# Attention softmax denominators: four probability tiles are added by VectorE alone, and TensorE accumulates the quads' sums in PSUM

## The chip, the core and the metric

The kernel runs on one core of one Trainium2 chip, in float32 (some matmul operands are stored as rounded float32, "fp32r"). The metric is the device time of one execution in microseconds (us). The kernel before takes 2178.01 us, the median of 3 runs (2177.9 to 2178.18). Two times that differ by more than about 0.2% (4.4 us) can be told apart.

## What is computed

A residual block of four stages on 2048 tokens of 512 channels: attention, a gated feed-forward layer, a state-space layer, and the same feed-forward layer again. The change is in the first. Cut to what matters:

```python
# x: (1, 2048, 512); 16 query heads, 4 key/value heads, head size 32
q = rope(rms_norm(x @ q_kernel)); k = rope(rms_norm(x @ k_kernel)); v = x @ v_kernel
logits  = jnp.einsum('btkgh,bskh->bkgts', q * 32 ** -0.5, k)
probs   = jax.nn.softmax(logits, axis=-1)
encoded = jnp.einsum('bkgts,bskh->btkgh', probs, v)
x = x + encoded @ out_kernel
```

No mask is applied, and the exponentials are taken without subtracting a maximum, so a softmax is: exp, a product of exp with v, a sum of exp over the keys (the denominator), and a division at the end.

## The kernel before

`build_attention` goes over the 2048 queries in 4 blocks (`b`) of 512. In a block there are 64 steps (`n`): 4 groups `g` (one key/value head with its 4 query heads) times 16 key tiles `s` of 128 keys. One step is:

- TensorE, `logits(b, n, half)`, twice: for two query heads each, keys by queries, into one of three PSUM slots (`at_slot`, 128x1024; L704).
- ScalarE: exp of each slot into half of a probability tile `probs` of 128x2048 (L573). `probs` is a ring of 4 such tiles, so the exp of step n waits until step n-4 has been used by everyone (the waits at L568 to L570).
- TensorE, `values(b, n-2)`: four matmuls of 32 output rows, one per query head, side by side in the four column groups of the array, accumulated over the 16 key tiles in `at_pv` (L715). Each float32 matmul shows as two in the trace.
- VectorE and GpSimd, `add_step` (L476 to L488): both add the tile of the step to the running sum `sums` of the group. VectorE has columns 0 to 1279, GpSimd columns 1280 to 2047. There are 15 additions per group on each (the first takes two tiles).

Once per group, at step s = 3 of the next group, TensorE multiplies the finished sum with ones (`denominators`, L726), which adds over the 128 partitions and leaves the denominators in `at_den`. VectorE then inverts them (`invert`, s = 3, L616), multiplies (`encode`, s = 5, L622), and splits the product for the output projection (`enc_low`, s = 9, L626; ScalarE does the other half of the split, L541). VectorE also prepares the next group's queries at s = 1 (`rows_q`: two casts, L606, and two subtractions, L610), which TensorE transposes in two parts at s = 6 and s = 8 (`turn_q`, L692), and ScalarE copies out (L562). The output projection of the block before (`project`, L739, 24 matmuls each) stands in front of the logits of steps 12 and 14.

Each engine runs its instructions in the order in which they are written, so a wait holds up all that stands behind it on that engine.

Of the kernel before, what the change touches and what calls it, by code (L numbers as in the profile page):

```python
# [13 lines left out]
F32 = mybir.dt.float32  # L14
F32R = mybir.dt.float32r
ALU = mybir.AluOpType
# [335 lines left out]
def build_attention(nc, new_sem, x_in, x_out, w_out, ident, q_all, k_stack, v_all, x_next, neg_half):  # L352
# [20 lines left out]
    DVE_COLS = 1280  # L373
# [19 lines left out]
    with ExitStack() as ctx:  # L393
# [35 lines left out]
        pool_added = sem("pool_added")  # L429
# [29 lines left out]
        def adds(b, n):  # L459


            return b * (KV_HEADS * (STEPS - 1)) + (n // STEPS) * (STEPS - 1) + max(n % STEPS, 1) + PRIME
# [12 lines left out]

        def add_step(engine, b, n, cols, added):  # L476

            s, acc = n % STEPS, sums[n // STEPS % 2]
            if s == 0:
                return  # L480
            engine.wait_ge(exp_done, exps(b, n, 1))
            if s == 1:
                engine.wait_ge(den_done, KV_HEADS * b + n // STEPS - 1 + PRIME)
                first = probs[:, (n - 1) % RING, cols]
            else:
                engine.wait_ge(added, adds(b, n - 1))
                first = acc[:, cols]
            engine.tensor_tensor(acc[:, cols], first, probs[:, n % RING, cols], ALU.add).then_inc(added, 1)  # L488

        with nc.Block() as block:  # L490
# [18 lines left out]
            @block.gpsimd  # L509
            def _(pool):  # L510
                pool.sem_inc(pool_added, PRIME)
                cols = slice(DVE_COLS, WIDE)
                with pool.Fori(0, BLOCKS) as b:
                    for n in range(N):
                        add_step(pool, b, n, cols, pool_added)
                        if n in WO_AT:
                            g = WO_AT.index(n)
                            with pool.If(b < 1):
                                pool.wait_ge(wo_hi_made, 1)
                                pool.tensor_tensor(wo_lo[:, g, :], wo_raw[:, g, :], wo_hi[:, g, :].bitcast(F32),  # L520
                                                   ALU.subtract).then_inc(wo_split, 1)
                        if n == N - 6:
                            with pool.If(b > BLOCKS - 2):
                                pool.wait_ge(veps_made, 1)
                                pool.tensor_tensor(rstd[:, :], veps[:, :], neg_half[:, 0:J],
                                                   ALU.pow).then_inc(rstd_made, 1)

            @block.scalar
            def _(act):
# [23 lines left out]
                with act.Fori(0, BLOCKS) as b:  # L553
                    for n in range(N):
# [9 lines left out]
                        for half in range(2):  # L564
                            act.wait_ge(qk_done, b * (2 * N) + 2 * n + half + 1)
                            if half == 0:
                                m = n - RING
                                act.wait_ge(pv_done, b * N + m + 1 + PRIME)  # L568
                                for added in (dve_added, pool_added):
                                    act.wait_ge(added, adds(b, m) if m >= 0 else adds(b - 1, m + N))  # L570
                            i = place["exp", n, half]
                            wide = probs[:, n % RING, half * 2 * BLOCK:(half + 1) * 2 * BLOCK]
                            act.activation(wide, slots[i % 3][:, :, :].rearrange("p h t -> p (h t)"),  # L573
                                           ACT.Exp, scale=SCALE).then_inc(exp_done, 1)
# [20 lines left out]
            def _(dve):  # L595
# [3 lines left out]

                def rows_q(b, g, unit):  # L600
# [13 lines left out]
                def invert(b, g):  # L614
                    dve.wait_ge(den_done, b * KV_HEADS + g + 1 + PRIME)
                    dve.reciprocal(inverse[:, :], den[:, :]).then_inc(inverted, 1)  # L616
# [37 lines left out]
                with dve.Fori(0, BLOCKS) as b:  # L654
                    for n in range(N):
                        g, s = divmod(n, STEPS)
                        add_step(dve, b, n, slice(0, DVE_COLS), dve_added)
# [6 lines left out]
                        for at, do in ((3, invert), (5, encode), (9, enc_low)):  # L664
                            if s == at:
                                if g:
                                    do(b, g - 1)
                                else:
                                    with dve.If(b > 0):
                                        do(b - 1, KV_HEADS - 1)  # L670
# [14 lines left out]
            def _(pe):  # L685
# [34 lines left out]
                def denominators(b, g):  # L720

                    for added in (dve_added, pool_added):
                        pe.wait_ge(added, adds(b, (g + 1) * STEPS - 1))
                    pe.wait_ge(inverted, b * KV_HEADS + g + PRIME)
                    for h in range(GROUP):
                        last = pe.matmul(den[h * HEAD:(h + 1) * HEAD, :], ones[:, :],  # L726
                                         sums[g % 2][:, h * BLOCK:(h + 1) * BLOCK], start=True, stop=True,
                                         tile_position=(0, h * HEAD))
# [19 lines left out]
                with pe.Fori(0, BLOCKS) as b:  # L748
                    for n in range(N):
# [19 lines left out]
                        logits(b, n, 1)  # L769
                        if s == 3:  # L770
                            if g:
                                denominators(b, g - 1)
                            else:
                                with pe.If(b > 0):
                                    denominators(b - 1, KV_HEADS - 1)
# [7 lines left out]
                denominators(last, KV_HEADS - 1)  # L783
# [1433 lines left out]
```

## Time and profile before

| | |
|---|---|
| median of 3 runs | 2178.01 us |
| span of the profiled execution, first to last instruction | 2171.0 us |
| median less that span | 7.0 us |
| attention steps, from the first logits to the last exp | 122 to 978 us of the span |
| feed-forward, state-space, feed-forward | from about 1007 us on |

The time of the profiled execution itself is not recorded apart from its span; the 7.0 us above are taken as what lies around the span.

In the profile "busy" is the share of time in which an engine executes; PE is TensorE, PEld its weight loads, DVE VectorE, ACT ScalarE and POOL GpSimd. Behind the busy time of a group of instructions stands the idle time of its engine just before them, with the instruction that ended that idle time. A row of the timeline merges neighbouring instructions of one kind; "x8" behind it is their number.

### The profile page before, as it was taken

How to read it: one execution, taken by the hardware profiler on the slowest of the kernel's cores; microseconds unless marked ns; L12 is line 12 of the kernel's file. 1: busy time of each engine (PE TensorE's matmuls, PEld its weight loads, DVE VectorE, ACT ScalarE, POOL GpSimd, SP SyncE). 2: the span in 40 equal slices, each digit the busy share in tenths (PEclk: the TensorE clock that was granted, in tenths of full speed). 3: DMA queues.
4: the chain of work that ended last, by engine and by line, in shares of the span. 5: the costliest groups of instructions: out<-in, count | busy, mean ns of one | idle time of the engine just before them, and what ended most of it. 6: DMA issues, size and time to landing. Idle time of an engine off the chain costs nothing. (4 is left out here: it accounts for less than half of the span.)

```text
span 2171.0 us, 28077 instructions
## 1 busy us (share of the span) xinstructions
PE 1852.9 (85%) x9036; PEld 1202.7 (55%) x9036; DVE 1559.7 (72%) x1779; ACT 1023.9 (47%) x1369; POOL 1101.9 (51%) x578
## 2 busy tenths in 40 slices
PE   7877778887887778777999994798988989899998
PEld 5732223332333333335878883567666676678886
DVE  6879998899989998995344435977778777634442
ACT  4566665666566656662322224444434444253221
POOL 5667876777677767773411104470642615462110
PEclk9989989999898989898999996899999999889999
DMA  2110000100010001003211014101000010052110
GB/s 89 29 40 1 1 1 1 39 1 1 1 39 0 1 1 59 0 1 133 90 59 40 18 59 134 38 20 39 10 24 24 19 39 10 18 191 73 58 38 21
DMA packets 36504, 79.35 MB, mean 37 GB/s; under 512 B 3376, under 2 KB 3504, under 8 KB 36272
## 3 DMA queue, kind: packets, MB, share of 16 engines
q1 hardware_dynamic: 36400, 78.00, 10.6%
q8 instruction: 61, 1.00, 0.2%
q14 instruction: 43, 0.35, 0.1%
HBM read 61.21 MB, written 16.78 MB: 36 GB/s over the span
## 5 line engine op out<-in xcount | busy, mean ns | idle before, releaser
L488 POOL TENSOR_TENSOR at_sums<-at_sums,at_probs 128x768 f32<-128x768 f32 x224 | 587.4, 2622 | 206.7 <-ACT at_probs L573 194.0
L573 ACT ACTIVATE at_probs<-at_slot 128x1024 f32<-128x1024 f32 x512 | 497.5, 1027 | 156.8 <-PE at_slot L704 99.6
L488 DVE TENSOR_TENSOR at_sums<-at_sums,at_probs 128x1280 f32<-128x1280 f32 x224 | 508.9, 2272 | 53.2 <-ACT at_probs L573 49.1
L704 PE MATMUL at_slot<-at_q_stack,k_stack 128*128 128x512 f32 x1024 | 352.5, 455 | 85.9 <-ACT at_q_stack L562 67.0
L704 PEld LDWEIGHTS at_slot<-at_q_stack,k_stack 128*128 128x128 f32 x1024 | 178.3, 202 | 368.7 <-ACT at_probs L573 232.6
L715 PE MATMUL at_pv<-at_probs,v_all 128*32 128x512 f32 x2048 | 296.7, 654 | 0.1
L1106 PE MATMUL f_gu_ps<-f_u_hi,f_gu_hi 128*128 128x512 f32 x704 | 282.6, 401 | 10.1 <-issue 7.4
L1106 PE MATMUL f_gu_ps<-f_u_lo,f_gu_hi 128*128 128x512 f32 x704 | 282.0, 401 | 0.0
L1034 DVE SCALAR_TENSOR_TENSOR f_h<-f_gu_ps,f_scale,f_act_g 128x512 f32<-128x512 f32 x88 | 66.0, 750 | 216.7 <-ACT f_act_g L975 216.6
L975 ACT ACTIVATE f_act_g<-f_gu_ps,f_scale 128x512 f32<-128x512 f32 x88 | 60.6, 688 | 237.7 <-PE f_gu_ps L1106 237.5
L1467 POOL TENSOR_TENSOR ss_spread_lo<-ss_upto,ss_la_lo 128x512 fp32r<-128x512 f32 x64 | 88.9, 1389 | 149.9 <-PE ss_seg L1955 77.8
L1106 PEld LDWEIGHTS f_gu_ps<-f_u_hi,f_gu_hi 128*128 128x128 f32 x704 | 135.0, 192 | 44.3 <-issue 9.9
L1106 PEld LDWEIGHTS f_gu_ps<-f_u_lo,f_gu_hi 128*128 128x128 f32 x704 | 134.9, 192 | 32.7
L1123 PE MATMUL f_acc<-f_dn_hi,f_h_hi 128*128 128x512 f32 x352 | 139.6, 396 | 0.0
L1123 PE MATMUL f_acc<-f_dn_hi,f_h_lo 128*128 128x512 f32 x352 | 139.2, 395 | 0.0
L1038 DVE TENSOR_TENSOR f_h_lo<-f_h,f_h_hi 128x512 fp32r<-128x512 f32 x88 | 64.1, 729 | 95.4 <-ACT f_h_hi L980 95.4
L932 POOL TENSOR_TENSOR f_rstd<-f_veps,neg_half 128x4 f32<-128x4 f32 x7 | 7.1, 1015 | 235.1 <-DVE f_veps L1007 235.0
L980 ACT ACTIVATE f_h_hi<-f_h 128x512 fp32r<-128x512 f32 x88 | 55.6, 632 | 128.7 <-PE f_acc L1123 85.2
L692 PE MATMUL at_slot<-ident,at_q_rows 128*128 128x128 f32 x272 | 45.9, 325 | 73.3 <-DVE at_q_rows L610 73.3
L939 POOL TENSOR_TENSOR f_y<-f_y,f_u 128x512 f32<-128x512 f32 x28 | 35.1, 1288 | 143.1 <-DVE f_u L1059 143.1
L945 POOL TENSOR_TENSOR f_gu_lo<-f_stage,f_gu_hi 128x1024 fp32r<-128x1024 f32 x22 | 53.3, 2422 | 100.1 <-ACT f_gu_hi L967 100.1
L1608 ACT ACTIVATE ss_mix<-ss_seg 128x512 f32<-128x512 f32 x64 | 36.7, 597 | 142.3 <-PE ss_inside L1993 88.2
(230 smaller groups left out, 3521.5 us busy)
## 6 DMA issues: line engine op xcount, KB each, us to landing
f_stage<-w_ffn SPq DMA_DIRECT2D x22, 512.0 KB, 3.7
f_stage<-w_ffn SPq DMA_DIRECT2D x22, 256.0 KB, 4.0
qkv_x<-x SPq DMA_DIRECT2D x16, 256.0 KB, 2.7
at_y<-x SPq DMA_DIRECT2D x4, 1024.0 KB, 5.4
x_next<-x_after_attention SPq DMA_DIRECT2D x4, 1024.0 KB, 7.9
f_y<-x_after_attention SPq DMA_DIRECT2D x4, 1024.0 KB, 5.6
x_next<-x_after_ffn SPq DMA_DIRECT2D x4, 1024.0 KB, 6.6
ss_res<-x_after_ffn SPq DMA_DIRECT2D x16, 256.0 KB, 2.6
```

Of the source, the lines that this page charges most:

```text
L488: engine.tensor_tensor(acc[:, cols], first, probs[:, n % RING, cols], ALU.add).then_inc(added, 1)
L573: act.activation(wide, slots[i % 3][:, :, :].rearrange("p h t -> p (h t)"), ACT.Exp, scale=SCALE).then_inc(exp_done, 1)
L704: last = pe.matmul(slots[i % 3][:, h, :], k_stack[:, g, s * P:(s + 1) * P], q_stack[g % 2][:, 2 * half + h, :], start=True, stop=True)
L715: last = pe.matmul(pv[h * HEAD:(h + 1) * HEAD, :], v_all[:, s, g * HEAD:(g + 1) * HEAD], probs[:, n % RING, h * BLOCK:(h + 1) * BLOCK], st ...
L945: pool.tensor_tensor(gu_lo[:, i].rearrange("p k n -> p (k n)"), raw[:, 0:GU], gu_hi[:, i].rearrange("p k n -> p (k n)").bitcast(F32), ALU. ...
L975: act.activation(act_g[:, :], gu_ps[:, slot(i), 0, :], ACT.Silu, scale=scale[:, 0, i:i + 1]).then_inc(silu_done, 1)
L980: act.activation(h_hi[:, i % 2, :], h[:, :], ACT.Copy).then_inc(hhi_made, 1)
L1034: dve.scalar_tensor_tensor(out=h[:, :], in0=gu_ps[:, slot(i), 1, :], scalar=scale[:, 1, i:i + 1], in1=act_g[:, :], op0=ALU.mult, op1=ALU.m ...
L1038: dve.tensor_tensor(h_lo[:, i % 2, :], h[:, :], h_hi[:, i % 2, :].bitcast(F32), ALU.subtract).then_inc(h_split, 1)
L1106: last = pe.matmul(gu_ps[:, slot(i), half, :], w[:, i, k, cols], v[:, k, :], start=(parts == "hi" and k == 0 and n == 0), stop=(parts == ( ...
L1123: last = pe.matmul(acc[:, j, :], a[:, i % 2, cols], w[:, i, :], start=(i == 0 and n == 0), stop=(i == I_TILES - 1 and n == len(terms) - 1))
L1467: last = pool.tensor_tensor(dst[:, :, :], upto[:, :].unsqueeze(1).to_broadcast([P, PART, P]), log[:, q, p * PART:(p + 1) * PART].bitcast(F ...
```

## The change

GpSimd no longer adds. VectorE adds whole tiles (2048 columns), but only inside quads of four steps: three additions per quad, into two alternating `sums` tiles. TensorE multiplies each quad's sum with ones, and the four quads of a group are accumulated in `at_den` (`start` at the first, `stop` at the last). `denominators` of a quad stands one quad later, at the quad's last step, between `values` and the second `logits` (before: once per group, behind the second `logits` of s = 3). `invert` moves from s = 3 to s = 4. GpSimd keeps the split of the output weights (now at the start of the stage, not spread over steps 20 to 36 of the first block) and a small power.

```diff
-    DVE_COLS = 1280
+    QUAD = 4
+    QUADS = N // QUAD
+    ADDS = QUAD - 1
...
-            return b * (KV_HEADS * (STEPS - 1)) + (n // STEPS) * (STEPS - 1) + max(n % STEPS, 1) + PRIME
+            return b * (QUADS * ADDS) + (n // QUAD) * ADDS + max(n % QUAD, 1) + PRIME
...
             @block.gpsimd
             def _(pool):
-                pool.sem_inc(pool_added, PRIME)
-                cols = slice(DVE_COLS, WIDE)
-                with pool.Fori(0, BLOCKS) as b:
-                    for n in range(N):
-                        add_step(pool, b, n, cols, pool_added)
...
+                pool.wait_ge(wo_hi_made, 1)
+                for g in range(KV_HEADS):
+                    pool.tensor_tensor(wo_lo[:, g, :], wo_raw[:, g, :], wo_hi[:, g, :].bitcast(F32),
+                                       ALU.subtract).then_inc(wo_split, 1)
+                pool.wait_ge(veps_made, 1)
+                pool.tensor_tensor(rstd[:, :], veps[:, :], neg_half[:, 0:J], ALU.pow).then_inc(rstd_made, 1)
...
-                                for added in (dve_added, pool_added):
-                                    act.wait_ge(added, adds(b, m) if m >= 0 else adds(b - 1, m + N))
+                                act.wait_ge(dve_added, adds(b, m) if m >= 0 else adds(b - 1, m + N))
...
+                def add_step(b, n):
+
+                    if n % QUAD == 0:
+                        return
+                    acc = sums[n // QUAD % 2]
+                    dve.wait_ge(exp_done, exps(b, n, 1))
+                    if n % QUAD == 1:
+                        dve.wait_ge(den_done, b * QUADS + n // QUAD - 1 + PRIME)
+                        first = probs[:, (n - 1) % RING, :]
+                    else:
+                        dve.wait_ge(dve_added, adds(b, n - 1))
+                        first = acc[:, :]
+                    dve.tensor_tensor(acc[:, :], first, probs[:, n % RING, :], ALU.add).then_inc(dve_added, 1)
...
                 def invert(b, g):
-                    dve.wait_ge(den_done, b * KV_HEADS + g + 1 + PRIME)
+                    dve.wait_ge(den_done, b * QUADS + (g + 1) * STEPS // QUAD + PRIME)
...
-                        add_step(dve, b, n, slice(0, DVE_COLS), dve_added)
+                        add_step(b, n)
...
-                        for at, do in ((3, invert), (5, encode), (9, enc_low)):
+                        for at, do in ((4, invert), (5, encode), (9, enc_low)):
...
-                def denominators(b, g):
-
-                    for added in (dve_added, pool_added):
-                        pe.wait_ge(added, adds(b, (g + 1) * STEPS - 1))
-                    pe.wait_ge(inverted, b * KV_HEADS + g + PRIME)
+                def denominators(b, i):
+
+                    g, first = i * QUAD // STEPS, i * QUAD % STEPS == 0
+                    pe.wait_ge(dve_added, adds(b, i * QUAD + QUAD - 1))
+                    if first:
+                        pe.wait_ge(inverted, b * KV_HEADS + g + PRIME)
                     for h in range(GROUP):
                         last = pe.matmul(den[h * HEAD:(h + 1) * HEAD, :], ones[:, :],
-                                         sums[g % 2][:, h * BLOCK:(h + 1) * BLOCK], start=True, stop=True,
-                                         tile_position=(0, h * HEAD))
+                                         sums[i % 2][:, h * BLOCK:(h + 1) * BLOCK], start=first,
+                                         stop=((i + 1) * QUAD % STEPS == 0), tile_position=(0, h * HEAD))
...
-                        logits(b, n, 1)
-                        if s == 3:
-                            if g:
-                                denominators(b, g - 1)
+                        if n % QUAD == QUAD - 1:
+                            i = n // QUAD - 1
+                            if i >= 0:
+                                denominators(b, i)
                             else:
                                 with pe.If(b > 0):
-                                    denominators(b - 1, KV_HEADS - 1)
+                                    denominators(b - 1, QUADS - 1)
+                        logits(b, n, 1)
```

TensorE in the kernel before, at step s = 3 of the second group (`at_slot` is a slot of logits, `at_pv` the values, `at_den` the denominators):

```order
L704 MATMUL at_slot0<-at_q_stack1,k_stack 128x512 [waits at_exp_done]
L704 MATMUL at_slot0<-at_q_stack1,k_stack 128x512
L715 MATMUL at_pv<-at_probs,v_all 32x512 [waits at_exp_done]
L715 MATMUL at_pv<-at_probs,v_all 32x512 x3
L470 REGISTER_ALU
L704 MATMUL at_slot1<-at_q_stack1,k_stack 128x512 [waits at_exp_done]
L704 MATMUL at_slot1<-at_q_stack1,k_stack 128x512
L723 ISA
L726 MATMUL at_den<-at_sums0,at_ones 32x512 [waits at_inverted,at_pool_added,at_dve_added]
L726 MATMUL at_den<-at_sums0,at_ones 32x512 x3
```

The same step in the changed kernel, where rows of this form (without `at_inverted` in three of four) come at every fourth step:

```order
L694 MATMUL at_slot0<-at_q_stack1,k_stack 128x512 [waits at_exp_done]
L694 MATMUL at_slot0<-at_q_stack1,k_stack 128x512
L705 MATMUL at_pv<-at_probs,v_all 32x512 [waits at_exp_done]
L705 MATMUL at_pv<-at_probs,v_all 32x512 x3
L713 REGISTER_ALU
L717 MATMUL at_den<-at_sums1,at_ones 32x512 [waits at_dve_added]
L717 MATMUL at_den<-at_sums1,at_ones 32x512 x3
L471 REGISTER_ALU
L694 MATMUL at_slot1<-at_q_stack1,k_stack 128x512 [waits at_exp_done]
L694 MATMUL at_slot1<-at_q_stack1,k_stack 128x512
```

The denominators have moved ahead of the second logits of the step, so that half a step's logits stand behind their wait.

VectorE in the kernel before, at the turn from one group to the next (`at_sums` is the running sum, `at_q_rows` the next group's queries):

```order
L488 TENSOR_TENSOR at_sums0<-at_sums0,at_probs 128x1280 [waits at_dve_added]
L481 REGISTER_ALU
L486 REGISTER_ALU [waits at_exp_done]
L488 TENSOR_TENSOR at_sums0<-at_sums0,at_probs 128x1280 [waits at_dve_added]
L481 REGISTER_ALU
L488 TENSOR_TENSOR at_sums1<-at_probs 128x1280 [waits at_den_done,at_exp_done]
L604 REGISTER_ALU
L606 ISA [waits at_q_turned]
L606 COPY at_q_rows<-q_all 128x16x32 x2
L610 TENSOR_TENSOR at_q_rows<-q_all,at_q_rows 128x16x32 [waits at_qhi_made]
```

The same place in the changed kernel:

```order
L586 REGISTER_ALU [waits at_exp_done]
L588 TENSOR_TENSOR at_sums1<-at_sums1,at_probs 128x2048 [waits at_dve_added]
L581 REGISTER_ALU
L583 REGISTER_ALU [waits at_exp_done]
L588 TENSOR_TENSOR at_sums0<-at_probs 128x2048 [waits at_den_done]
L594 REGISTER_ALU
L596 ISA [waits at_q_turned]
L596 COPY at_q_rows<-q_all 128x16x32 x2
L600 TENSOR_TENSOR at_q_rows<-q_all,at_q_rows 128x16x32 [waits at_qhi_made]
```

The additions are wider and no longer stand at every step; the first of each quad takes two tiles and waits for the denominators of the quad before the last. The order of the other work on VectorE is kept, but for the inversion.

## Rows read from the trace of the kernel before

**Rows 1.** The page: busy time of each engine, granted TensorE clock in 40 slices.
```profile
PE 1852.9 (85%) x9036; PEld 1202.7 (55%) x9036; DVE 1559.7 (72%) x1779; ACT 1023.9 (47%) x1369; POOL 1101.9 (51%) x578
...
PEclk9989989999898989898999996899999999889999
```

**Rows 2.** Busy time by stretch: start:end, length, engines (instructions), granted clock, DMA.
```profile
122.00:978.00 856.00, 691.42 (x3580) 283.70 (x3584) 781.92 (x367) 544.79 (x575) 638.98 (x243) 0.91 0.03 9
...
510.00:531.00 21.00, 17.18 (x86) 7.33 (x84) 18.68 (x11) 12.30 (x14) 10.60 (x4) 0.82 0.00 1
531.00:541.00 10.00, 9.54 (x54) 3.62 (x50) 9.93 (x4) 9.07 (x10) 9.69 (x5) 1.00 0.01 2
541.00:565.00 24.00, 16.92 (x90) 7.00 (x90) 23.83 (x11) 13.23 (x15) 20.24 (x8) 0.86 0.01 1
```

**Rows 3.** Groups of instructions, 122 to 978 us: count, busy us, mean ns, idle before.
```profile
L488 POOL TENSOR_TENSOR at_sums<-at_sums,at_probs 128x768 f32<-128x768 f32 x222 | 583.6, 2629 | 206.6 <-ACT at_probs L573 194.0
L488 DVE TENSOR_TENSOR at_sums<-at_sums,at_probs 128x1280 f32<-128x1280 f32 x221 | 504.4, 2282 | 53.1 <-ACT at_probs L573 49.1
L573 ACT ACTIVATE at_probs<-at_slot 128x1024 f32<-128x1024 f32 x512 | 497.5, 1027 | 156.8 <-PE at_slot L704 99.6 <-DVE at_sums L488 45.6 <-POOL at_sums L488 10.6
...
L616 DVE RECIPROCAL at_inverse<-at_den 128x512 f32<-128x512 f32 x15 | 50.2, 3349 | 0.0
...
L715 PEld LDWEIGHTS at_pv<-at_probs,v_all 128*32 128x32 f32 x2040 | 41.7, 112 | 102.1 <-issue 80.4 <-ACT at_probs L573 16.2 <-ACT at_pv_sb L537 5.5
...
L634 DVE TENSOR_TENSOR at_y<-at_y,at_slot 128x512 f32<-128x512 f32 x12 | 7.7, 679 | 6.0 <-PE at_slot L739 6.0
```

**Rows 4.** Timeline of VectorE, around s = 1 to 4 of a group.
```profile
550.78 3.12 DVE L488 TENSOR_TENSOR at_sums<-at_probs 128x1280 f32<-128x1280 f32 x1
553.82 4.03 DVE L606 CAST at_q_rows<-q_all 128x512 fp32r x2
557.88 4.38 DVE L610 TENSOR_TENSOR at_q_rows<-q_all,at_q_rows 128x512 fp32r<-128x512 f32 x2
562.18 3.00 DVE L488 TENSOR_TENSOR at_sums<-at_sums,at_probs 128x1280 f32<-128x1280 f32 x2
565.10 3.35 DVE L616 RECIPROCAL at_inverse<-at_den 128x512 f32<-128x512 f32 x1
```

**Rows 5.** Timeline of TensorE and ScalarE in the same stretch, and their idle time.
```profile
562.39 1.96 PE L692 MATMUL at_slot<-ident,at_q_rows 128*128 128x128 f32 x8 [5.77 <-DVE at_q_rows L610]
...
564.39 1.02 ACT L562 ACTIVATE at_q_stack<-at_slot 128x1024 fp32r<-128x1024 f32 x1 [6.69 <-PE at_slot L692]
```

**Rows 6.** Timeline of ScalarE in an undisturbed stretch: first and last of five steps.
```profile
529.94 1.94 ACT L573 ACTIVATE at_probs<-at_slot 128x1024 f32<-128x1024 f32 x2 [0.27 <-PE at_slot L704]
...
540.57 1.02 ACT L573 ACTIVATE at_probs<-at_slot 128x1024 f32<-128x1024 f32 x1 [0.19 <-PE at_slot L704]
```

**Rows 7.** Timeline of TensorE in that stretch.
```profile
532.42 1.07 PE L715 MATMUL at_pv<-at_probs,v_all 128*32 128x512 f32 x8
533.42 1.20 PE L704 MATMUL at_slot<-at_q_stack,k_stack 128*128 128x512 f32 x4
534.54 1.07 PE L715 MATMUL at_pv<-at_probs,v_all 128*32 128x512 f32 x8
```

**Rows 8.** Timeline of VectorE where GpSimd does not hold it up.
```profile
115.07 0.75 DVE L606 CAST at_q_rows<-q_all 128x512 fp32r<-128x512 f32 x2
115.86 1.29 DVE L610 TENSOR_TENSOR at_q_rows<-q_all,at_q_rows 128x512 fp32r<-128x512 f32 x2
...
528.87 1.49 DVE L488 TENSOR_TENSOR at_sums<-at_sums,at_probs 128x1280 f32<-128x1280 f32 x1 [1.62 <-ACT at_probs L573]
...
995.93 0.69 DVE L626 TENSOR_TENSOR at_enc_lo<-at_enc,at_enc_hi 128x512 fp32r<-128x512 f32 x1 [0.70 <-ACT at_enc_hi L541]
```

**Rows 9.** TensorE: the query transposes and the output projection, with their neighbours.
```profile
367.60 0.50 PE L739 MATMUL at_slot<-at_wo_hi,at_enc_hi 128*128 128x512 f32 x1
...
373.29 0.63 PE L704 MATMUL at_slot<-at_q_stack,k_stack 128*128 128x512 f32 x2
...
410.56 1.04 PE L692 MATMUL at_slot<-ident,at_q_rows 128*128 128x128 f32 x8
411.35 0.48 PE L704 MATMUL at_slot<-at_q_stack,k_stack 128*128 128x512 f32 x1
```

**Rows 10.** TensorE at the stage's end: last projection before the last denominators.
```profile
988.00 0.40 PE L739 MATMUL at_slot<-at_wo_hi,at_enc_lo 128*128 128x512 f32 x1
...
990.01 1.07 PE L726 MATMUL at_den<-at_sums,at_ones 128*32 128x512 f32 x8 [1.61 <-DVE at_sums L488]
```

**Rows 11.** What TensorE waited for before the denominators: us, times.
```profile
DVE at_sums L488: 26.7, 18
```

More of the change, by code:

```diff
@@ L428, in build_attention @@
         dve_added = sem("dve_added")
-        pool_added = sem("pool_added")
         den_done = sem("den_done")
@@ L474, in released @@
                 engine.wait_ge(y_made, J * (b - 1) + 2 * k + 2 + PRIME)
[L476 to L488, printed above, removed]
         with nc.Block() as block:
@@ L510, in _ @@
             def _(pool):
-                pool.sem_inc(pool_added, PRIME)
-                cols = slice(DVE_COLS, WIDE)
-                with pool.Fori(0, BLOCKS) as b:
-                    for n in range(N):
-                        add_step(pool, b, n, cols, pool_added)
[L516 to L526, printed above, removed]
+                pool.wait_ge(wo_hi_made, 1)
[4 more added lines that the diff above has]
+                pool.tensor_tensor(rstd[:, :], veps[:, :], neg_half[:, 0:J], ALU.pow).then_inc(rstd_made, 1)
             @block.scalar
@@ L782, in _ @@
                     project(last, k, k, range(KV_HEADS - 1))
-                denominators(last, KV_HEADS - 1)
+                denominators(last, QUADS - 1)
                 for k in range(2):
```

## The prediction

> **What bounds the kernel now.** I began with the page: TensorE is busy 85% of the span, VectorE 72%, and the granted TensorE clock flickers between eight and ten tenths in the first half [rows 1]. That average hides the stage. The busy time by stretch shows the attention steps as 856 us in which VectorE is busy 781.92, TensorE 691.42, GpSimd 638.98 and ScalarE 544.79, at a clock of 0.91 [rows 2]. So VectorE comes first, and next I asked for its groups. The additions are 504.4 us in 221 pieces of 2282 ns (beside 16 first additions), and GpSimd's are 2629 ns [rows 3].
>
> Are these the durations of the work? No. Where GpSimd does not hold it up, an addition of 1280 columns takes 1.49 us [rows 8]; beside GpSimd it takes 3.12 [rows 4]. The casts and subtractions of `rows_q` go the same way: 0.75 + 1.29, or 2.08 us from start to end, alone [rows 8], but from 553.82 to 562.18, 8.4 us, beside GpSimd [rows 4]. The two engines hold each other up. What reads PSUM does not suffer: the inversion is 3.35 us beside GpSimd and 3349 ns on average, and the `y` additions 679 ns [rows 3, 4].
>
> Last came the timeline, for what this does to others. `rows_q` ends at 562.18, TensorE has waited 5.77 us for it and ScalarE 6.69 [rows 5]. Between such stalls there are quiet stretches: from 529.94 to 540.57 ScalarE makes five steps, (540.57 - 529.94) / 5 = 2.126 us each [rows 6]. In them TensorE is the pace: values start at 532.42 and 534.54, with four logits from 533.42 without a gap [rows 7], while ScalarE has 0.19 us idle per step waiting for TensorE [rows 6]. The clock is 1.00 of its 2.4 GHz there; it is 0.82 and 0.86 in the stretches that hold the stalls, so part of them is at 1.2 GHz [rows 2]. I read the lower level as a result of the idling.
>
> **VectorE's side of the change.** It loses 60 additions of 1280 columns per block, 240 in all, and gains 12 of 2048 columns per group, 192 in all. No row has 2048 columns. From below: 1.49 us, the narrower one. From above: what 3.12 us would be for 2048 columns, 3.12 x 1.6 = 5.0. I take the line through the undisturbed 0.69 us for 512 columns and 1.49 for 1280 [rows 8]: (1.49 - 0.69) / 768 = 1.04 ns a column, so 2048 take 1.49 + 0.80 = 2.29 us. Near it because GpSimd, which made the long ones, has nothing to do in this stage any more but four splits of the output weights at its start and one power. The Trainium skill (VectorE: DVE Perf Modes, on the SBUF-source errata) gives a float32 tensor_tensor (N + 151) / 0.96 ns, which is 2291 ns at 2048; the sum by it would be the same, and no run here shows it yet.
>
> VectorE per group: 12 x 2.29 = 27.5, `rows_q` 2.08, inversion 3.35, `encode` and `enc_low` 0.69 each by the 0.69 us row [rows 3, 8]: 34.3 us. Sixteen groups make 549, and with 12 `y` additions at 0.68 some 557 us, against 782 now [rows 2].
>
> What the rows leave open is whether an engine at rest gives back all of the 1.6 us or a part. The Trainium skill (SBUF — State Buffer, Who interferes with whom) says that VectorE and GpSimd share a pair of ports, that a VectorE instruction with two SBUF inputs contends there with GpSimd's reads, and that the engines' other ports are nobody else's. By that all of it comes back; the trace agrees, with 1.49 us where GpSimd has no turn and 3.12 us where it has.
>
> **TensorE's side, which becomes the pace.** 856 us now [rows 2]. After, from the first logits:
> - 256 steps x 2.126 = 544.3 us [rows 6].
> - Denominators: 16 groups of four column-tiled matmuls per block instead of 4, so 63 inside the steps. The shape is that of `values`. Eight pieces occupy 1.07 us [rows 10], the first of them overlapping what precedes; two rounds of four column groups behind `values` without a change of tile should start the next instruction about 0.9 later. Bounds: 0.5 and 1.07. 63 x 0.9 = 56.7.
> - Query transposes: from 410.56 to 411.35, 0.8 each, 32 of them: 25.6 [rows 9].
> - Output projection inside the steps: from 367.60 to 373.29, 5.7 each, 6 of them: 34.2 [rows 9].
>
> Sum 660.8 us. ScalarE has 1.94 us of exp a step [rows 6], 16 x 1.94 = 31.0 a group, and copies of about 1.02 twice and 0.6 twice: 34.3, below TensorE's 660.8 / 16 = 41.3, and VectorE's 34.3 is below it too.
>
> **What is left of the waits.** `values` waits for the copy of `at_pv`, 5.5 us in all [rows 3]; that stays. The other copy of ScalarE's (0.6 us, 16 times) should cost about half: 5. Slots that wait for the `y` additions after a projection, 6 x 0.5 = 3; the cold start and the turns of the loop 5. That is 18 estimated from nearby rows, between 5 and 30.
>
> VectorE, though under the pace on average, runs late in the first half of a group. At s = 1 an addition, `rows_q`, two additions and then the inversion stand in a row: 2.29 + 2.08 + 4.58 + 3.35 = 12.3 us from the exp of s = 1. Two things wait for it. The ring: the exp of step 8 needs the addition of step 5, which I find done at about 17 us after the exp of s = 0, and needed at 19. And the denominators of a group's first quad (s = 7) need `inverted`: done at about 2.1 + 12.3 = 14.5. TensorE comes to them about 1.94 + 0.7 us before the end of the exp of s = 7; with 2.13 a step, 0.9 for the quad at s = 3 and 0.8 for the turn at s = 6 that end is at 7 x 2.13 + 0.9 + 0.8 + some 1 of waits = 17.6, so 15.0. Half a microsecond of cover. Queued behind that wait is half a step of logits, and behind these ScalarE. I put 0.3 us a group on it, 5 in all; if VectorE is 1.5 us later than I think, it costs 16 to 24.
>
> `rows_q` done by about s = 3 is in time for s = 6, so the 5.77 us stall goes [rows 5], and with the idling the half-speed stretches.
>
> **The end of the stage.** The last denominators waited until 990.01, the last projection before them starts at 988.00 [rows 10] and takes 0.23 to the next start; so VectorE's late additions cost 1.8 us, and that goes. All behind it (from 1007 us) is untouched.
>
> **The sum.** 660.8 + 18 + 5 = 684 us for 856: 172 saved, and 1.8 at the end: 174. The span 2171.0 becomes 1997; with 7.0 us around it the time is 2004 us.
>
> **Rivals.**
> 1. *The hand-off paces.* TensorE now stops for VectorE four times as often, ahead of half a step of logits. Today it waits 26.7 us in 18 places for the additions [rows 11], 1.5 each. 63 of such are 93 us: 2097; with half of them 2050. For it: VectorE's late first half, as above. Against: today's waits come from a VectorE that is busy 91% of the stage, and it would be at 557 / 684 = 81%. Chance 0.15.
> 2. *The lower clock stays.* If it is not the idling that brings 1.2 GHz, the stage runs at 0.91: 660.8 / 0.91 = 726, 65 us more: 2069. Against: 1.00 in the only stretch without a stall, in which TensorE is busy 9.54 of 10 us [rows 2]. Chance 0.05.
> 3. *Slower than before: the long additions are not GpSimd's doing.* If 2048 columns take the disturbed price of 5.0 us, 192 are 960 us, and VectorE with its 16 inversions, `rows_q` and the rest (another 117) needs 1077 where the stage took 856: 221 more, 2399. It decides from about (856 - 117) / 192 = 3.8 us an addition. For it: most additions are long today, 2282 ns on average [rows 3]. Against: 1.49 us with ScalarE and TensorE at full work around it [rows 8]; only GpSimd differs. Chance 0.03.
> 4. *All waits gone*, TensorE's bare sum: 2171.0 - (856 - 660.8) - 1.8 + 7.0 = 1981. Chance 0.05.
>
> **How the numbers follow.** My forecast has 0.72, with its own range of 1985 to 2030 (waits 5 to 47 us on top of the sum, and the denominators' bounds of -25 and +11). The range for 8 in 10 reaches up into the first two rivals: 1982 to 2058. Faster by over 0.2% (4.4 us, about what a measurement can tell) holds in all but the third and in what I have not thought of: 0.96; within 0.2%: 0.01; slower: 0.03.
>
> **What would show it.** Right: additions of 2048 columns near 2.29 us with little spread; `rows_q` 2.1 us; no idle time of ScalarE before the query copies; exp starts 2.13 us apart in most steps and about 3.0 at every fourth; a granted clock near 1.00 from 122 us to the stage's end at about 806; idle time before the denominators under 10 us. Wrong: over 1 us of idling before each denominators or before the exp of every fourth step (first rival); a clock near 0.9 without idling (second); additions over 3 us (third). A shift of the later stages by anything but the same amount would be a thing that I have left out.

## The result and the profile after

The changed kernel takes 1987.49 us, the median of 4 runs (1986.37 to 1988.93), against 2177.95 us before (4 runs, 2172.23 to 2178.18). The ratio is 0.9134, with a 95% interval of 0.912 to 0.9148: 190 us faster (the two medians alone give 0.9126, inside that interval). It was forecast at 2004, between 1982 and 2058. Timed again beside other kernels it was 1988.71 us, ratio 0.9137 (0.9124 to 0.915), where 1986 to 1989 was expected.

The page after, where before had [rows 1]: the engines' busy time and the granted clock.

```profile
PE 1822.2 (92%) x9420; PEld 1196.6 (60%) x9420; DVE 1315.0 (66%) x1731; ACT 1017.8 (51%) x1369; POOL 468.9 (24%) x338
...
PEclk9989999999999999799999888998998989899999
```

The attention steps as one stretch (columns as in [rows 2]):

```profile
122.00:797.00 675.00, 664.78 (x3972) 279.61 (x3976) 545.22 (x325) 538.94 (x575) 12.65 (x5) 1.00 0.04 12
```

The stage has shrunk from 856 to 675 us. TensorE is busy in 664.78 of them, and the clock has gone from 0.91 to 1.00. The order of the engines is turned round: VectorE, busy for 781.92 us of 856 before, now has 545.22 (557 forecast).

The groups of instructions of that stretch, against [rows 3]:

```profile
L549 ACT ACTIVATE at_probs<-at_slot 128x1024 f32<-128x1024 f32 x512 | 496.6, 1029 | 128.7 <-PE at_slot L694 125.6 <-PE at_pv L705 2.1 <-DVE at_sums L588 0.2
...
L588 DVE TENSOR_TENSOR at_sums<-at_sums,at_probs 128x2048 f32<-128x2048 f32 x127 | 292.8, 2305 | 16.7 <-ACT at_probs L549 14.6
...
L588 DVE TENSOR_TENSOR at_sums<-at_probs 128x2048 f32<-128x2048 f32 x64 | 146.8, 2294 | 104.5 <-ACT at_probs L549 104.5
L717 PE MATMUL at_den<-at_sums,at_ones 128*32 128x512 f32 x504 | 66.0, 594 | 5.1 <-DVE at_inverse L606 5.1
L606 DVE RECIPROCAL at_inverse<-at_den 128x512 f32<-128x512 f32 x15 | 50.2, 3350 | 0.0
...
L600 DVE TENSOR_TENSOR at_q_rows<-q_all,at_q_rows 128x512 fp32r<-128x512 f32 x32 | 21.8, 723 | 0.5
...
L596 DVE CAST at_q_rows<-q_all 128x512 fp32r x32 | 12.1, 420 | 0.0
```

An addition of 2048 columns takes 2305 and 2294 ns where 1280 columns took 2282 on average. The casts are at 420 ns, the subtractions at 723, and the inversion is where it was. The waits have turned too. ScalarE no longer waits for additions (0.2 us, before 45.6 for VectorE's and 10.6 for GpSimd's) and waits for logits alone, 125.6 us (99.6 before); VectorE waits 119 us for exps.

ScalarE and TensorE in two ordinary steps with a quad's denominators between them, against [rows 6, 7]:

```profile
439.31 1.94 ACT L549 ACTIVATE at_probs<-at_slot 128x1024 f32<-128x1024 f32 x2 [0.19 <-PE at_slot L694]
...
442.29 1.94 ACT L549 ACTIVATE at_probs<-at_slot 128x1024 f32<-128x1024 f32 x2 [1.04 <-PE at_slot L694]
...
444.42 1.94 ACT L549 ACTIVATE at_probs<-at_slot 128x1024 f32<-128x1024 f32 x2 [0.19 <-PE at_slot L694]
```

```profile
439.67 1.07 PE L705 MATMUL at_pv<-at_probs,v_all 128*32 128x512 f32 x8
...
440.55 1.04 PE L717 MATMUL at_den<-at_sums,at_ones 128*32 128x512 f32 x8
...
441.52 1.20 PE L694 MATMUL at_slot<-at_q_stack,k_stack 128*128 128x512 f32 x4
```

The plain step is 444.42 - 442.29 = 2.13 us, the step with denominators 2.98, so a quad costs 0.85 us of TensorE's time. On TensorE it is the same: 1.85 us from values to logits, where [rows 7] have 1.00.

The place where VectorE is latest, s = 4 to 7 of a group, on VectorE, TensorE and ScalarE:

```profile
387.02 3.35 DVE L606 RECIPROCAL at_inverse<-at_den 128x512 f32<-128x512 f32 x1
...
390.29 2.23 DVE L588 TENSOR_TENSOR at_sums<-at_probs 128x2048 f32<-128x2048 f32 x1
...
390.52 1.07 PE L717 MATMUL at_den<-at_sums,at_ones 128*32 128x512 f32 x8 [0.34 <-DVE at_inverse L606]
...
392.43 0.68 DVE L612 TENSOR_TENSOR at_enc<-at_pv_sb,at_inverse 128x512 f32<-128x512 f32 x1
...
393.21 0.62 ACT L518 ACTIVATE at_enc_hi<-at_enc 128x512 fp32r<-128x512 f32 x1
```

The denominators wait 0.34 us for the inversion. And `encode` ends at 393.11, just as ScalarE comes to its half of the split (393.21), a wait that the prediction does not count.

The end of the stage and the start of the next, on TensorE, against [rows 10]:

```profile
806.27 1.06 PE L717 MATMUL at_den<-at_sums,at_ones 128*32 128x512 f32 x8
...
822.89 3.65 PE L1075 MATMUL f_gu_ps<-ident,x_next 128*128 128x128 f32 x16 [4.66 <-PEq L477]
```

The denominators no longer wait there. From the last exp's end to the next stage's start it is 26.2 us, before 28.2, as forecast (1.8 less). From there to the end it is 1162.1 us, before 1164.1.

### The profile page after: what moved, and what is told of

Read it like the earlier page. It is cut to its first block and busy times, and to the rows that moved or that the text cites. A ratio compares the mean times of both kernels' runs of the same rounds, so it can differ in the third digit from the quotient of the medians.

```text
span 1985.0 us, 27776 instructions
## 1 busy us (share of the span) xinstructions
PE 1822.2 (92%) x9420; PEld 1196.6 (60%) x9420; DVE 1315.0 (66%) x1731; ACT 1017.8 (51%) x1369; POOL 468.9 (24%) x338
## 3 DMA queue, kind: packets, MB, share of 16 engines
q8 instruction: 65, 1.06, 0.2%
## 5 line engine op out<-in xcount | busy, mean ns | idle before, releaser
L549 ACT ACTIVATE at_probs<-at_slot 128x1024 f32<-128x1024 f32 x512 | 496.6, 1029 | 128.7 <-PE at_slot L694 125.6
L694 PE MATMUL at_slot<-at_q_stack,k_stack 128*128 128x512 f32 x1024 | 318.5, 425 | 6.1 <-ACT at_probs L549 5.0
L694 PEld LDWEIGHTS at_slot<-at_q_stack,k_stack 128*128 128x128 f32 x1024 | 168.2, 188 | 245.0 <-ACT at_probs L549 184.9
L588 DVE TENSOR_TENSOR at_sums<-at_sums,at_probs 128x2048 f32<-128x2048 f32 x128 | 295.1, 2305 | 16.7 <-ACT at_probs L549 14.6
L705 PE MATMUL at_pv<-at_probs,v_all 128*32 128x512 f32 x2048 | 272.7, 605 | 0.1
L588 DVE TENSOR_TENSOR at_sums<-at_probs 128x2048 f32<-128x2048 f32 x64 | 146.8, 2294 | 104.5 <-ACT at_probs L549 104.5
L1767 DVE TENSOR_TENSOR ss_mix<-ss_mix,ss_cb 128x512 f32<-128x512 f32 x64 | 98.7, 1586 | 5.5 <-ACT ss_mix L1600 5.5
L705 PEld LDWEIGHTS at_pv<-at_probs,v_all 128*32 128x32 f32 x2048 | 40.3, 108 | 93.8 <-issue 69.1
L1679 DVE SCALAR_TENSOR_TENSOR ss_mixed<-ss_line,ss_conv,ss_mixed 128x512 f32<-128x512 f32 x108 | 88.2, 817 | 2.6
```

Source lines behind the costliest of these rows:

```text
L588: dve.tensor_tensor(acc[:, :], first, probs[:, n % RING, :], ALU.add).then_inc(dve_added, 1)
L694: last = pe.matmul(slots[i % 3][:, h, :], k_stack[:, g, s * P:(s + 1) * P], q_stack[g % 2][:, 2 * half + h, :], start=True, stop=True)
L705: last = pe.matmul(pv[h * HEAD:(h + 1) * HEAD, :], v_all[:, s, g * HEAD:(g + 1) * HEAD], probs[:, n % RING, h * BLOCK:(h + 1) * BLOCK], st ...
L1679: ins = dve.scalar_tensor_tensor(out=dst[:, :], in0=src[:, k:k + BLOCK], scalar=conv_sb[:, n, k:k + 1], in1=dst[:, :], op0=ALU.mult, op1=A ...
L1767: dve.tensor_tensor(part, part, cb[:, q, :].unsqueeze(1).to_broadcast([P, PART, P]), ALU.mult).then_inc(mix_made, 1)
```

## The experiments

The theory was that GpSimd's additions had stretched VectorE's, that this alone set the pace, and that TensorE is the pace now. The main rival: the reordering into quads made the kernel fast, whoever adds.

**GpSimd's additions left out of the kernel before.** The columns 1280 to 2047 of the sums are filled with ones, so the result is not a softmax; what is left of the work is timed.

```diff
-                        add_step(pool, b, n, cols, pool_added)
+                for k in range(2):
+                    pool.memset(sums[k][:, DVE_COLS:WIDE], 1.0).then_inc(pool_added, 1)
```

> The kernel before, with GpSimd's additions left out (columns 1280 to 2047 of the sums are ones; VectorE adds its 1280 columns as before, one set of denominators per group). Theory (GpSimd's additions stretch VectorE's, and that alone set the pace): additions fall to 1.49 us, rows_q to 2.1 us, no idle time before the query transposes, and TensorE paces the stage. By the changed kernel's 672.6 us from first to last exp, less 48 x 0.85 us for the denominators that this one does not have: about 632 us, and 1986 - 41 = about 1946 us. Rival (the stage was slow because every exp waits for an addition at every step, in an order that leaves no slack, whoever adds): less than half of the gain, over 2060 us.

Measured: 1947.65 us, ratio 0.8953 (0.8938 to 0.8968). Its two groups of additions:

```profile
L488 DVE TENSOR_TENSOR at_sums<-at_sums,at_probs 128x1280 f32<-128x1280 f32 x224 | 336.4, 1502 | 85.8 <-ACT at_probs L571 83.5
...
L488 DVE TENSOR_TENSOR at_sums<-at_probs 128x1280 f32<-128x1280 f32 x16 | 23.9, 1493 | 70.1 <-ACT at_probs L571 70.1
```

VectorE's work and its order are those of before, and 228 us are gone. That is the whole price of GpSimd's help: the stretching of VectorE, and beside it the exps' direct waits for GpSimd's own additions, 10.6 us before [rows 3], which this run takes away too. The changed kernel is 40 us slower than this one; the run on TensorE below puts 29 of them on its denominators and 11 on VectorE's wider work. The rival falls: no quads were needed.

**GpSimd given useless additions in the changed kernel.**

```diff
+                        if n % STEPS:
+                            pool.wait_ge(exp_done, exps(b, n, 1))
+                            for r in range(3):
+                                pool.wait_ge(idle_made, ...)
+                                pool.tensor_tensor(spare, wo_raw[:, r, 0:240], wo_raw[:, r, 240:480],
+                                                   ALU.add).then_inc(idle_made, 1)
```

> The changed kernel, with GpSimd given additions that nobody uses and nobody waits for: at each of the 15 steps of a group three two-input additions of 240 columns, on tiles that VectorE does not touch in this loop. Theory (GpSimd's two-input reads hold up VectorE's instructions, whatever tiles they touch): VectorE's additions lengthen from 2.29 us by about one such piece (estimated at 0.6 us from the 1.83 us that 768 columns took), rows_q from 2.1 to over 4 us, VectorE passes TensorE as the pace at about 45 us a group, and the time is 2040 to 2150 us. Rival (what stretched VectorE was both engines working on the same probability tiles and waiting in turn for them): no change, 1986 to 1992 us.

Measured: 2265.99 us, ratio 1.042 (1.0402 to 1.0437). That is more than the theory's range, and not all of it is VectorE's: the last exp starts at 859 us of the span, but TensorE then waited 215 us for the last additions. On VectorE these stand behind the next stage's normalisation, which waits for GpSimd's power, and that power stood behind the useless pieces, 1.24 us each on average. So I ran it with two pieces per step.

> As p1, with two unused additions of 240 columns per step in place of three: with three, GpSimd needed 1.24 us for each, fell behind the stage and held up its end (its small power comes behind them), so that the time did not tell what VectorE lost. Theory (shared reads): two such pieces fit into a step, the stage's end follows the last exp as in the changed kernel, VectorE's additions still take 2.5 to 2.7 us and TensorE still waits for the inversion at s = 7: 2020 to 2060 us. Rival (only GpSimd's late end cost time): within 5 us of 1987.

Measured: 2079.89 us, ratio 0.9556 (0.9541 to 0.957); over the range again. VectorE's groups in it, from 122 to 860 us:

```profile
L601 DVE TENSOR_TENSOR at_sums<-at_sums,at_probs 128x2048 f32<-128x2048 f32 x124 | 336.7, 2716 | 9.6 <-ACT at_probs L562 6.9
L601 DVE TENSOR_TENSOR at_sums<-at_probs 128x2048 f32<-128x2048 f32 x62 | 157.0, 2532 | 80.9 <-ACT at_probs L562 80.1
L619 DVE RECIPROCAL at_inverse<-at_den 128x512 f32<-128x512 f32 x15 | 50.2, 3345 | 0.0
L613 DVE TENSOR_TENSOR at_q_rows<-q_all,at_q_rows 128x512 fp32r<-128x512 f32 x32 | 35.1, 1136 | 0.5
L609 DVE CAST at_q_rows<-q_all 128x512 fp32r x32 | 27.2, 891 | 0.0
```

TensorE at s = 7 of a group, and at the stage's end:

```profile
421.46 1.34 PE L730 MATMUL at_den<-at_sums,at_ones 128*32 128x512 f32 x8 [3.13 <-DVE at_inverse L619]
...
903.39 1.93 PE L730 MATMUL at_den<-at_sums,at_ones 128*32 128x512 f32 x8 [20.68 <-DVE at_sums L601]
```

The useless pieces touch no tile that VectorE uses here, and only GpSimd's power stands behind them. Yet VectorE's instructions with two inputs in SBUF and its casts take 0.24 to 0.50 us longer (the largest are `encode` and `enc_low`, from 677 and 683 to 1181 and 1183 ns). The inversion, which reads PSUM, does not, nor do the `y` additions, with one input in SBUF and one in PSUM (684 ns in the median in both kernels). The Trainium skill (SBUF — State Buffer, Who interferes with whom) has just this, two SBUF inputs against GpSimd's reads over a shared pair of ports, and the traces agree: 2294 and 2305 ns alone, 2532 and 2716 beside it. The casts have one SBUF input, so this does not cover them; that they lengthen is shown, why is not.

Against the changed kernel 91 us are lost. In the profiled execution (2087.27 us, the slowest of the four) the end of the stage is 21 us longer, again GpSimd's late end, and the steps are 73 us longer. Of these 44 are TensorE's idling for the inversion at s = 7: 48.7 us in 15 places, where the changed kernel has 5.1. VectorE needs 14.9 us from the addition of s = 1 to the end of the inversion, and 12.1 in the changed kernel; these 2.8 us more, on top of 0.34, make the 3.13 us of the row. The other 29 are not taken apart. Part of them is the slower work behind each idling: the transposes after it take 1.91 us instead of 1.04, and the steps have a granted clock of 0.95, so TensorE is at 1.2 GHz for part of them.

**Is TensorE the pace? Three of four sets of denominators left out.** The denominators are then sums over the last quad of each group only.

```diff
+                    if (i + 1) * QUAD % STEPS:
+                        pe.sem_inc(den_done, 1)
+                        return
```

> The changed kernel, but only the last quad of each group is multiplied with ones (the other three quads are left out of the denominators; VectorE's work and all waits stay). Theory (TensorE is the pace, a quad's denominators cost 0.85 us there): 48 x 0.85 = 41 us less, about 1946 us. Rival (the hand-off from VectorE paces): less than 15 us less, over 1970 us.

Measured: 1958.97 us, ratio 0.9001 (0.8986 to 0.9016): 29 us less than the 1988 of the changed kernel, between the two. What became of the other 12? ScalarE's waits in it:

```profile
ACT at_enc_hi L518 <- DVE at_enc L612: 24.3, 16, 13.1
```

13.1 us of these are at the stage's end, as in the changed kernel; the other 11.2 are new, 0.75 a group, before ScalarE's half of the split. 29 + 11 is 40 of the 41 of TensorE's sum. So TensorE is the pace, and less than 1 us a group behind it stands `encode` on VectorE.

**Fewer, larger sums: whole groups and octets.**

```diff
-    QUAD = 4
+    QUAD = 16        # whole groups; octets: 8
...
-                        if n % QUAD == QUAD - 1:
+                        if n % QUAD == 3:
```

> The changed kernel with one running sum per group instead of quads (15 additions of 2048 columns on VectorE, one set of denominators per group at s = 3). Theory: TensorE saves 48 x 0.85 = 41 us, VectorE gains 48 x 2.29 = 110 us and becomes the pace with 15 x 2.29 + 6.8 = 41.2 us a group against TensorE's 37.3: between 1985 and 2015 us, with idle time of ScalarE before exps that ends with an addition. Rival (quads are what made the kernel fast): over 2060 us.

Measured: 2024.2 us, ratio 0.9305 (0.929 to 0.932); a little over the range.

> The changed kernel with eights in place of quads (14 additions a group, denominators twice a group, at steps 3 and 11). Theory: TensorE saves 32 x 0.85 = 27 us, VectorE gains 32 x 2.29 = 73 us: 38.9 us a group on VectorE against 38.1 on TensorE, so both are at the limit and the waits between them take the saving: 1970 to 1995 us. Rival (TensorE alone paces, VectorE has slack to spare): 1986 - 27 = 1959 us.

Measured: 2031.4 us, ratio 0.9333 (0.9318 to 0.9349). A miss, over the range by 36: 44 us slower than quads though TensorE has less to do. The kernel with whole groups shows it at s = 4 to 8, on VectorE, ScalarE and TensorE:

```profile
404.84 2.23 DVE L588 TENSOR_TENSOR at_sums<-at_sums,at_probs 128x2048 f32<-128x2048 f32 x1
...
406.98 0.68 DVE L612 TENSOR_TENSOR at_enc<-at_pv_sb,at_inverse 128x512 f32<-128x512 f32 x1
...
407.70 0.63 ACT L518 ACTIVATE at_enc_hi<-at_enc 128x512 fp32r<-128x512 f32 x1 [4.11 <-DVE at_enc L612]
...
409.29 1.22 PE L694 MATMUL at_slot<-at_q_stack,k_stack 128*128 128x512 f32 x2 [3.75 <-ACT at_q_stack L539]
410.44 1.94 PE L705 MATMUL at_pv<-at_probs,v_all 128*32 128x512 f32 x8
```

One more addition, that of s = 4, stands ahead of `encode`. ScalarE then waits 4.11 us for it at s = 7, with the query copy and the exps queued behind the wait, TensorE waits 3.75 us for the copy, and values then take 1.94 us instead of 1.06. In octets the same wait is 3.6 us in each of 15 groups. Quads escape because they have no addition at s = 4, which is 2.3 of the 3.6 us. The rest is that quads have denominators at s = 7 and octets have none, so that ScalarE comes earlier: its last exp before the split starts 12.6 us after the addition of s = 1 in octets, 14.0 in quads.

**`encode` earlier, ScalarE's half of the split later**, in quads (f3 below) and in octets (f2):

```diff
-                        if s == 7:
+                        if s == 8:
                             if g:
                                 enc_high(b, g - 1)
...
-                        for at, do in ((4, invert), (5, encode), (9, enc_low)):
+                        for at, do in ((4, invert), (4, encode), (9, enc_low)):
```

> The changed kernel with two small moves: VectorE's encode stands right behind the inversion at s = 4 (before: behind the addition of s = 5), and ScalarE's half of the split at s = 8, behind the second query copy (before: at s = 7, ahead of it). Theory (what TensorE has left to wait for in the quads kernel is only 0.3 us for the inversion and some 0.5 us a group at s = 7): at most 16 x 0.6 = 10 us less, 1977 to 1987 us. Rival (the late encode costs the quads kernel as much as the octets kernel): 1955 us or less.

Measured: 1988.71 us beside 1988.71 for the changed kernel, ratio 0.9143 (0.913 to 0.9155): nothing, just above the expected range and far from the rival's 1955. The step of s = 7 is 0.5 us shorter and the next ones longer by as much, as it must be where TensorE has no gap.

> The octets kernel with the same two moves. Theory (in octets and whole groups ScalarE stood at s = 7 for 4.11 us, waiting for an encode that was queued behind a late addition, and TensorE behind ScalarE; that wait and the half clock after it ate the saving): the stall goes, 16 x 3 us and more are back, and with 27 us less of denominators it beats the quads: 1965 to 1980 us. Rival (VectorE at 38.9 us a group is simply too full): the stall moves elsewhere and it stays over 2010 us.

Measured: 1976.39 us, ratio 0.9091 (0.9076 to 0.9105): 55 us less than octets without the moves, and 12 us less than the changed kernel on the same chip, the fastest here with the whole computation. What it waits for:

```profile
PEld at_den L717 <- DVE at_sums L588: 27.7, 16, 1.8
...
ACT at_probs L549 <- DVE at_sums L588: 19.9, 50, 2.5
```

VectorE is the pace for part of each group now (615.52 us busy in 662.5).

**Query rows later, into the gap of the octets at s = 8** (g1, with the moves of f2). I took VectorE to be too full in the first half of a group only.

```diff
-    Q_AT = (6, 8)
+    Q_AT = (11, 13)
...
-                        if s == 1:
+                        if s == 8:
                             if g + 1 < KV_HEADS:
                                 rows_q(b, g + 1, b * KV_HEADS + g + 1)
```

> The octets kernel with earlier encode (f2), and rows_q moved from s = 1 to s = 8, where octets have no addition, with the query transposes at s = 11 and 13 (before: 6 and 8). Theory (VectorE is full in the first half of a group only, where ScalarE waited 19.9 us for additions and TensorE 13.2 us before the denominators): these waits go and the groups fall from 38.6 us to TensorE's 38.1: 6 to 14 us less than f2, 1962 to 1971 us. Rival (VectorE is full over the whole group): as f2, 1974 to 1979 us.

Measured: 2058.82 us, ratio 0.9466 (0.9453 to 0.9479), 82 us worse than f2 and outside both expected ranges. Its VectorE and TensorE at s = 11:

```profile
428.30 1.29 DVE L600 TENSOR_TENSOR at_q_rows<-q_all,at_q_rows 128x512 fp32r<-128x512 f32 x2
...
429.72 1.97 PE L682 MATMUL at_slot<-ident,at_q_rows 128*128 128x128 f32 x8 [4.19 <-DVE at_q_rows L600]
...
432.47 1.94 PE L705 MATMUL at_pv<-at_probs,v_all 128*32 128x512 f32 x8
```

This is the stall of [rows 5] again, made by hand: VectorE comes to s = 8 late, TensorE to s = 11 early, and 4.19 us of idling and, behind it, transposes and values of nearly twice the length follow. It is 67.3 us of idling in 16 places, and the granted clock from 122 to 780 us is 0.93.

With whole groups and the same moves:

> Whole groups (15 additions) with the same moves. Theory: TensorE would need 37.3 us a group, VectorE needs 41.2, so VectorE paces, without the stall of 4 us that e2 had: 1990 to 2010 us, more than octets. Rival (TensorE paces here too): 1955 us.

Measured: 2079.87 us, ratio 0.9569 (0.9554 to 0.9584), a miss by the same stall (97.0 us in 15 places, up to 6.6 each); it says nothing on whole groups.

> g1 with the query transposes at s = 13 and 15 in place of 11 and 13. In g1 TensorE came to the transposes of s = 11 4.19 us before VectorE had made the query rows, since VectorE runs behind the exps and TensorE ahead of them, and then worked at 1.2 GHz for a while. Theory: two steps and a set of denominators later (2 x 2.13 + 0.85 = 5.1 us) the rows are ready, the stall goes, and the groups come to TensorE's 38.1 us and some waits: 1962 to 1976 us. Rival (the work that was moved to s = 8 makes VectorE too late for the rest of the group): over 1985 us.

Measured: 2002.13 us, ratio 0.9198 (0.9185 to 0.921). Here the transposes come two steps later, at s = 13 and 15. That stall is gone, and f2 is still 26 us better: ScalarE's wait for additions is up from 19.9 to 35.2 us, and the projections wait for `enc_low`, 9.2 us inside the steps (the other 5.7 of the row are at the stage's end, as in the changed kernel), where f2 has 3.2 (three places each):

```profile
ACT at_probs L549 <- DVE at_sums L588: 35.2, 52, 4.5
...
PE at_slot L730 <- DVE at_enc_lo L616: 14.9, 4, 5.7
```

My idea of a VectorE that has room in the second half was wrong, and the rival of this last run held.

## Why the prediction was right

**VectorE's prices.** 2.29 us was forecast from two points and came at 2.29 to 2.31; `rows_q` and the inversion came as in [rows 8, 4]. The formula of the Trainium skill (VectorE: DVE Perf Modes, on the SBUF-source errata), 2291 ns, is met by the median of 2291.

The 1.49 us was read as VectorE's price without GpSimd ("where GpSimd has no turn"). GpSimd was not at rest there:

```profile
525.79 20.66 POOL L488 TENSOR_TENSOR at_sums<-at_sums,at_probs 128x768 f32<-128x768 f32 x7 [4.11 <-ACT at_probs L573]
```

GpSimd works through all of [rows 8]'s addition at 528.87. There it was GpSimd that was held up: the first of the seven pieces in this row, which starts together with a VectorE addition of 1.49 us at 525.76, takes 3.14 us, and the shortest piece of the stage 1.81. So the price was right, but the row alone did not show an engine at rest; the run without GpSimd's additions does, with 1502 and 1493 ns as the means of all 240. The row also shows what sharing is worth: of two additions that meet, one waits, and the pair takes some 1.49 + 1.81 = 3.3 us for 2048 columns, an estimate from these rows, where VectorE alone takes 2.29.

That all of GpSimd's cost would come back was the step on which everything stood; leaving out its additions and giving them back under another name show it from both sides.

**TensorE as the pace.** The sum of 660.8 us is confirmed in kind: a busy time of 664.78 in 675, nothing gained where only VectorE's and ScalarE's waits were moved (f3), and 41 us accounted for where 48 sets of denominators went. The term of the denominators was 0.9 us and is 0.85, 3 us too much over 63.

**The waits.** I had put 23 us on them. From the first logits to the end of the last exp it is 796.65 - 122.0 = 674.7 us; less 544.3 + 53.6 + 25.6 + 34.2 = 657.7 it leaves 17. The wait for the inversion was forecast at 0.3 us a group and 5 in all; it is 0.34 and 5.1. The rest, 12 for 18, was sized too large.

**What I left out.** In looking for who waits for VectorE's late first half I named the ring and the inversion, and overlooked ScalarE's half of the split at s = 7, with the query copy queued behind it. The trace of before had it as one of ScalarE's longest waits:

```profile
ACT at_enc_hi L541 <- DVE at_enc L622: 86.3, 16, 14.8
```

14.8 us of it are at the stage's end; the other 71.5 are 4.8 a group, beside the 77.0 for the query copies that the prediction names. In quads the wait is just met, by 0.1 us in the group shown above, and that the time was right there was luck, as no term of the sum stood for it; but it is what decided the octets, the whole groups and part of the cut denominators.

**The clock** went to 1.00 when the stalls went, as forecast, and fell again in each experiment that brought one back: over the steps it is 0.95 with the useless additions (two pieces), 0.95 and 0.96 in whole groups and octets, 0.93 and 0.91 in the two runs that repeat the stall of [rows 5], and 1.00 without GpSimd's additions and in f2 and f3.

**The rest of the 16.5 us.** The stage as above 9; the stages behind, 2 us shorter, which is within the scatter (in the other runs this part, the same work each time, takes 1161 to 1166 us); and 5.3 around the span. I had taken 7.0 us for that, the median less the profiled span. In the changed kernel the profiled execution took 1986.7 us with a span of 1985.0, which is 1.7. Later runs of the kernel before lie between 2170.76 and 2178.36 us, so its span of 2171.0 most likely belongs to an execution near 2173, and the 7.0 was a difference of two executions.

**The rivals.** The hand-off does not pace: 5.1 us before the denominators for the inversion, 0.7 for additions, not 93. Its price was also too high: the 26.7 us in 18 places of [rows 11] add the waits of TensorE's weight loads (15.3 in 9) to those of its matmuls (11.4 in 9), so 63 times 1.5 counts them double. The clock does not stay low. The long additions were GpSimd's doing.

## What to carry to other kernels

Before an elementwise load is shared out between VectorE and GpSimd, look at what VectorE's instructions take when GpSimd is still; if they double beside it, the second engine may be worth less than nothing: here VectorE alone, with all the columns, is 190 us faster than both. Work that moves to VectorE must be counted by place as well as in sum: for each wait on one of its results, add up what stands ahead of it since the last exp, and look through every engine that has such a wait, with what is queued behind. A stall of 4 us on TensorE costs more than 4, since the work behind it is slower for a while (1.94 us instead of 1.06 for the values after it, with the query rows moved to s = 8).

## What was not expected of the hardware

- A useless piece of 240 columns took GpSimd 0.69 us with VectorE at rest, behind the last exp, and 1.56 us (two per step) or 1.57 us (three) beside it: VectorE holds it up as well. The 1.24 us above is a mean over both.
- VectorE's casts, with one SBUF input, suffered in proportion more than its additions: 420 to 891 ns, where additions went from 2305 to 2716.
- After 4.2 us of idling in one place the transposes took 1.97 us instead of 1.03 and the next values 1.94 instead of 1.06.
